# Routed experts in three products of rounded high and low parts, and a rearranged last feed-forward

## What was changed

The routed experts' weights get float32r high parts (rounded by ScalarE) and low parts (the rest, by GpSimd): four experts in the last group of the shared experts, four in the first tile steps. Each float32 product of a tile becomes three float32r products: high by high, high by low, low by high. The tile's own rows and hidden rows are rounded by ScalarE and their low parts made by VectorE; ScalarE takes over the copy of the result. Every expert gets at least one tile, so tile j needs no expert after j. The number of tiles stays 72. In the last feed-forward, two column operations go from VectorE to GpSimd and three to ScalarE, and TensorE's up product is cut in halves with the down product between them.

```diff
             def tile_up(j, b):
...
+                    if j < E:
+                        pe.wait_ge(w_lo, 2 * NS + 2 * j + 1)
                     seen(pe, T["xT"], j, 1, 1, NT)
                     for k in range(KD):
-                        mm = pe.matmul(PS[:, b], exT[:, b, k, :], w13_sb[:, bass.ds(e, 1), k, :].rearrange("p a n -> p (a n)"),
-                                       start=(k == 0), stop=(k == KD - 1))
+                        hi = w13_hi[:, bass.ds(e, 1), k, :].rearrange("p a n -> p (a n)")
+                        lo = w13_lo[:, bass.ds(e, 1), k, :].rearrange("p a n -> p (a n)")
+                        pe.matmul(PS[:, b], exT_hi[:, b, k, :], hi, start=(k == 0), stop=False)
+                        pe.matmul(PS[:, b], exT_hi[:, b, k, :], lo, start=False, stop=False)
+                        mm = pe.matmul(PS[:, b], exT_lo[:, b, k, :], hi, start=False, stop=(k == KD - 1))
...
             def tile_down(j, b):
...
                     for k in range(KI):
-                        mm = pe.matmul(PS[:, 4 + b, 0:D], ehT[:, k, :], w2_sb[:, bass.ds(e, 1), k, :].rearrange("p a n -> p (a n)"),
-                                       start=(k == 0), stop=(k == KI - 1))
+                        pe.matmul(PS[:, 4 + b, 0:D], ehT_hi[:, k, :], hi, start=(k == 0), stop=False)
+                        pe.matmul(PS[:, 4 + b, 0:D], ehT_hi[:, k, :], lo, start=False, stop=False)
+                        mm = pe.matmul(PS[:, 4 + b, 0:D], ehT_lo[:, k, :], hi, start=False, stop=(k == KI - 1))
...
             pe.wait_ge(M["routed"], 1)
-            pe.wait_ge(exp_in, 2 * E * 16)
...
             for s in range(-6, SEQ + 2):
-                ffn_up(s + 1)
+                ffn_half(s + 1, 0)
                 p_turn(s - 1)
+                ffn_down(s - 2)
+                ffn_half(s + 1, 1)
                 if s % 2:
                     q_turn((s - 1) // 2 + 2)
-                ffn_down(s - 2)
...
+            def weights_hi_routed(e):
+                nc.scalar.copy(w13_hi[:, e], w13_sb[:, e]).then_inc(w_hi, 1)
+                nc.scalar.copy(w2_hi[:, e], w2_sb[:, e]).then_inc(w_hi, 1)
...
             def shared_step(g, b):
+                if g == G - 1:
+                    act.wait_ge(exp_in, 2 * E * 16)
+                    act.wait_ge(scattered, 16 * TOP * SEQ)
+                    act.wait_ge(S["xT_psum"], G * KD)
                 for n in range(NS * KI):
+                    if g == G - 1:
+                        weights_hi_routed(n)
...
             def tile_step(j, b):
+                if j + 3 < E - HI_IN_ROWS:
+                    weights_hi_routed(HI_IN_ROWS + j + 3)
+                hidden_copy(j)
                 tile_copy(j + 3, 1 - b)
-                hidden_copy(j)
+                tile_result(j - 1, 1 - b)
                 tile_tanh(j + 2, b)
...
(GpSimd, behind the row scatters)
+            for e in range(E):
+                pool.wait_ge(w_hi, 2 * NS + 2 * e + 1)
+                pool.tensor_tensor(w13_lo[:, e], w13_sb[:, e], w13_hi[:, e].bitcast(F32), ALU.subtract).then_inc(w_lo, 1)
+                pool.wait_ge(w_hi, 2 * NS + 2 * e + 2)
+                pool.tensor_tensor(w2_lo[:, e], w2_sb[:, e], w2_hi[:, e].bitcast(F32), ALU.subtract).then_inc(w_lo, 1)
...
             def ffn_center(q):
+                    pool.tensor_scalar(fvar[:, b, :], fmv[:, b, :, 1], 1.0, EPS, ALU.mult, ALU.add)
+                    pool.tensor_scalar(fminus[:, b, :], fmv[:, b, :, 0], -1.0, 0.0, ALU.mult, ALU.add).then_inc(F["var"], 1)
...
+            def fscales(q):
+                    nc.scalar.mul(fgate[:, c, :], fstep[:, c, :], winv[:, 0:1])
+                    nc.scalar.mul(fup[:, c, :], fstep[:, c, :], winv[:, 1:2])
+                    nc.scalar.mul(ffloor[:, c, :], finv[:, q % 2, :], floor_scale[:, 0:1]).then_inc(F["scales"], 1)
...
(VectorE)
+            def tile_low(j, b):
+                    dve.tensor_tensor(exT_lo[:, b].rearrange("p k n -> p (k n)"), PS[:, 2, 0:D],
+                                      exT_hi[:, b].rearrange("p k n -> p (k n)").bitcast(F32), ALU.subtract).then_inc(T["xT"], 1)
+            def hidden_low(j):
+                    dve.tensor_tensor(ehT_lo[:].rearrange("p k n -> p (k n)"), PS[:, 3, 0:INTER],
+                                      ehT_hi[:].rearrange("p k n -> p (k n)").bitcast(F32), ALU.subtract).then_inc(T["hT"], 1)
             def tile_step(j, b):
+                hidden_low(j)
+                tile_low(j + 3, 1 - b)
                 tile_hidden(j + 2, b)
-                tile_result(j, b)
...
-                    dve.tensor_scalar(fminus[:, b, :], fmv[:, b, :, 0], -1.0, None, ALU.mult)
-                    dve.tensor_scalar(fvar[:, b, :], fmv[:, b, :, 1], EPS, None, ALU.add).then_inc(F["var"], 1)
...
-                    dve.tensor_scalar(fgate[:, c, :], fstep[:, c, :], winv[:, 0:1], None, ALU.mult)
-                    dve.tensor_scalar(fup[:, c, :], fstep[:, c, :], winv[:, 1:2], None, ALU.mult)
-                    dve.tensor_scalar(ffloor[:, c, :], finv[:, b, :], wscale[:, 1:2], EPS, ALU.mult, ALU.mult).then_inc(F["scales"], 1)
```

More of the change, by code:

```diff
@@ L109, in build @@
         gate = sb("gate", [P, TOP, SEQ])
-        w13_sb = sb("w13_sb", [P, E, KD, 2 * INTER])
-        w2_sb = sb("w2_sb", [P, E, KI, D])
+        with ExitStack() as raw_:
+            w13_sb = sb("w13_sb", [P, E, KD, 2 * INTER], at=raw_)
+            w2_sb = sb("w2_sb", [P, E, KI, D], at=raw_)
+        w13_lo = sb("w13_lo", [P, E, KD, 2 * INTER], F32R)
+        w2_lo = sb("w2_lo", [P, E, KI, D], F32R)
         sw13_hi = sb("sw13_hi", [P, NS, KD, 2 * INTER], F32R)
@@ L119, in build @@
         winv = sb("winv", [P, 4])
+        floor_scale = sb("floor_scale", [P, 1])
         with ExitStack() as t_:
@@ L148, in build @@
             mrstd = sb("mrstd", [P, GS], at=m_)
[L149 to L181, removed]
+            with ExitStack() as n_:
+                mxn = sb("mxn", [P, SEQ, D], at=n_)
+                with ExitStack() as a_:
+                    mxT = sb("mxT", [P, 2, KD, GT], at=a_)
+                    qT = sb("qT", [P, 2, KD, P], at=a_)
+                    k_pair = sb("k_pair", [P, 2, KD, 2, P], at=a_)
+                    prob = sb("prob", [P, 2, H, P], at=a_)
+                    rmax = sb("rmax", [P, H], at=a_)
+                    rden = sb("rden", [P, H], at=a_)
+                    oraw = sb("oraw", [P, 4, P], at=a_)
+                    onrm = sb("onrm", [P, D], at=a_)
+                    oT = sb("oT", [P, KD, P], at=a_)
+                    with ExitStack() as a0_:
+                        record = sb("record", [P, RING, REC], at=a0_)
+                        logT = record[0:E, (SEQ - RING) % RING, :].rearrange("p (b n) -> p b n", b=2)
+                    with ExitStack() as a1_:
+                        stats = sb("stats", [P, 6], at=a1_)
+                        mv = sb("mv", [P, 4, 2], at=a1_)
+                        varp = sb("varp", [P, 2], at=a1_)
+                        rstd = sb("rstd", [P, 2], at=a1_)
+                        xn = sb("xn", [P, D], at=a1_)
+                        xT = sb("xT", [P, KD, P], at=a1_)
+                        kv = sb("kv", [P, 2, 2 * D], at=a1_)
+                        V = sb("V", [P, 2, H, SLOT], at=a1_)
+                        yrow = sb("yrow", [P, 2, TOP, D], at=a1_)
+                with ExitStack() as s_:
+                    mxT_hi = sb("mxT_hi", [P, 2, KD, GT], F32R, at=s_)
+                    hT_hi = sb("hT_hi", [P, 2, KI, GT], F32R, at=s_)
+                    hT_lo = sb("hT_lo", [P, 2, KI, GT], F32R, at=s_)
+                    hid = sb("hid", [P, 2, GT], at=s_)
+                    sw13_lo = sb("sw13_lo", [P, NS, KD, 2 * INTER], F32R, at=s_)
+                    mxT_lo = sb("mxT_lo", [P, 2, KD, GT], F32R, at=s_)
+                    sw2_lo = sb("sw2_lo", [P, NS, KI, D], F32R, at=s_)
@@ L215, in build @@
             raw2 = w2_sb[:, 2 + NS * 2:2 + NS * 3]
-            assert 2 + NS * 3 == E
+            assert 2 + NS * 3 == E and NS * KI == E // 2
             with ExitStack() as e_:
+                w2_hi = sb("w2_hi", [P, E, KI, D], F32R, at=e_)
+                w13_hi = sb("w13_hi", [P, E, KD, 2 * INTER], F32R, at=e_)
                 ex = sb("ex", [P, 2, D], at=e_)
-                exT = sb("exT", [P, 2, KD, P], at=e_)
+                exT_hi = sb("exT_hi", [P, 2, KD, P], F32R, at=e_)
+                exT_lo = sb("exT_lo", [P, 2, KD, P], F32R, at=e_)
                 etanh = sb("etanh", [P, 2, INTER], at=e_)
@@ L224, in build @@
                 eh = sb("eh", [P, 2, INTER], at=e_)
-                ehT = sb("ehT", [P, KI, P], at=e_)
+                ehT_hi = sb("ehT_hi", [P, KI, P], F32R, at=e_)
+                ehT_lo = sb("ehT_lo", [P, KI, P], F32R, at=e_)
                 ey = sb("ey", [P, 2, D], at=e_)
+            HI_IN_ROWS = E // 2
         with ExitStack() as f_:
@@ L277, in build @@
         w_hi, w_lo = sem("shared_w_hi"), sem("shared_w_lo")
```

(82 more changed lines are left out.)

## The computation

```python
# first layer: routed experts
for e in range(N_EXPERTS):
    gate_e = jnp.sum(jnp.where(idx == e, weights, 0.0), axis=1)
    h = jax.nn.silu(xt @ w1[e].T) * (xt @ w3[e].T)
    y = y + gate_e[:, None] * (h @ w2[e].T)
# second layer: feed-forward of inner width 1024
def _act_quant(x):
    scale = 127.0 / jnp.clip(jnp.max(jnp.abs(x), axis=-1, keepdims=True), 1e-05)
    xq = jnp.clip(jnp.round(x * scale), -128.0, 127.0) / scale
    return x + jax.lax.stop_gradient(xq - x)
def _bitlinear(x, w):
    return jnp.einsum('bsi,oi->bso', _act_quant(x), _weight_quant(w))
gate = jax.nn.silu(_bitlinear(x, w_gate))
up = _bitlinear(x, w_up)
return _bitlinear(gate * up, w_down)
```

## Baseline

| | |
|---|---|
| time, median of 3 | 1328.84 us (1327.9 to 1329.53) |
| the profiled execution | 1328.43 us, span 1326.5 us, mean granted clock 0.97 |
| 612 to 830 us (routed experts) | of 218.0: PE 217.1, DVE 84.1, ACT 73.2, POOL 0; clock 0.99 |
| 510 to 612 us (shared experts) | of 102.0: PE 96.1, DVE 51.3, ACT 28.3, POOL 39.9; clock 1.00 |
| 1165 to 1311 us (last feed-forward) | of 146.0: PE 113.0, DVE 133.9, ACT 73.9, POOL 78.5; clock 1.00 |
| ACT copy 128x512 f32 to float32r | 0.59 us |
| POOL subtraction 128x1024 and 128x512, float32r out | 2.37 and 1.29 us |
| the last of 64 row scatters | starts at 561.2 us |

### Profiler output for the unedited kernel

The page is one execution under the profiler, slowest core; times in us unless marked ns, Lnnn a source line. Parts: engine busy times, 40 slices in busy tenths (PEclk is TensorE's granted clock), DMA queues, the critical chain, the costliest instruction groups (busy, mean ns, idle before and its releaser), DMA issues.

```text
span 1326.5 us, 26122 instructions
## 1 busy us (share of the span) xinstructions
PE 1192.9 (90%) x9810; PEld 880.4 (66%) x9810; DVE 854.9 (64%) x1609; ACT 652.6 (49%) x1186; POOL 415.2 (31%) x539
## 2 busy tenths in 40 slices
PE   7999968999998889998999999489999999677776
PEld 4566637777776478885666666378888888445454
DVE  1532117899996664453333333389999998599996
ACT  2222228889885223222333333167777777455454
POOL 1110022332330247700000000656665653155553
PEclk9899979999999989999999999689999999999999
DMA  7332144446650122201222222201011100000001
GB/s 255 106 134 89 72 163 146 137 128 202 208 160 2 48 100 104 100 1 48 87 88 88 88 88 76 68 25 34 25 34 33 34 26 1 1 13 28 28 25 36
DMA packets 64329, 103.86 MB, mean 78 GB/s; under 512 B 9104, under 2 KB 47680, under 8 KB 63696
## 3 DMA queue, kind: packets, MB, share of 16 engines
q1 hardware_dynamic: 50800, 58.14, 13.3%
q0 software_dynamic: 13408, 44.05, 10.5%
HBM read 60.22 MB, written 41.94 MB: 77 GB/s over the span
## 4 chain that ended last, share of the span: by engine, by line
PE 74%; DVE 10%; ACT 6%; issue 5%; POOL 2%; DMA 1%; SPq 1%; POOLq 0%; DVEq 0%; ACTq 0%
PE banks L973 9%; PE banks L802 7%; PE banks L983 5%; PE banks L810 5%; PE banks L760 4%; PE banks L844 4%; PE banks L831 4%; PE banks L634 4%; PE banks L625 3%; PE banks L819 2%; DVE fp L1732 2%; PE banks L657 2%; PE banks L908 2%; PE banks L906 2%; PE banks L907 2%
## 5 line engine op out<-in xcount | busy, mean ns | idle before, releaser
L1430 DVE TENSOR_REDUCE rmax<-banks 128x16 f32<-128x2048 f32 x64 | 146.6, 2291 | 57.6 <-PE banks L760 57.5
L503 POOL DMA_INDIRECT yrow<-placed_y,place x64 | 63.7, 995 | 289.6 <-DMA placed_y<-ey 273.7
L802 PE MATMUL banks<-ident,prob 128*128 128x128 f32 x1024 | 140.0, 280 | 15.3 <-ACT prob L1110 11.7
L1110 ACT COPY prob<-banks 128x512 f32<-128x512 f32 x256 | 138.0, 591 | 19.7 <-PE banks L802 19.2
L1437 DVE TENSOR_TENSOR prob<-banks,rmax 128x2048 f32<-128x2048 f32 x64 | 146.4, 2287 | 1.1
L973 PE MATMUL banks<-w_sb,exT 128*128 x288 | 137.3, 600 | 0.6 <-ACT exT L1232 0.6
L802 PEld LDWEIGHTS banks<-ident,prob 128*128 128x128 f32 x1024 | 112.9, 142 | 29.3 <-ACT prob L1110 18.8
L1137 ACT ACTIVATE prob<-prob 128x2048 f32<-128x2048 f32 x64 | 122.7, 1918 | 18.9 <-DVE prob L1437 18.9
L1667 DVE SCALAR_TENSOR_TENSOR eact<-etanh,banks 128x256 f32<-128x256 f32 x72 | 30.3, 421 | 135.2 <-ACT etanh L1244 135.2
L1025 PE MATMUL banks<-wgu_q,fxT 128*128 128x512 bf16 x256 | 67.7, 390 | 34.7 <-DVE fp L1732 33.4
L983 PEld LDWEIGHTS banks<-w_sb,ehT 128*128 128x128 f32 x288 | 54.6, 190 | 38.8 <-issue 35.0
(11 more groups left out here) (216 smaller groups left out, 2726.7 us busy)
## 6 DMA issues: line engine op xcount, KB each, us to landing
placed_x<-zeros SPq DMA_DIRECT2D x8, 1152.0 KB
ex<-placed_x SPq DMA_DIRECT2D x72, 128.0 KB, 2.1
placed_y<-ey SPq DMA_DIRECT2D x72, 128.0 KB, 1.7
qkv_table<-trec SPq DMA_DIRECT2D x16, 512.0 KB, 2.6
w_sb<-in_w SPq DMA_DIRECT2D x10, 512.0 KB, 4.4
wst<-in_w_gu POOLq DMA_DIRECT2D x4, 1024.0 KB, 6.1
out<-resid SPq DMA_DIRECT2D x32, 128.0 KB, 1.7
w_sb<-in_w SPq DMA_DIRECT2D x10, 256.0 KB, 4.8
```

What stands on the lines that cost most here:

```text
L503: pool.indirect_dma_start(yrow[:, b, c, :], None, placed_y, bass.IndirectOffsetOnAxis(ap=place[:, s, c:c + 1].bitcast(U32), axis=0))\
L802: mm = pe.transpose(PS[:, 4 + r % 2, c * P:(c + 1) * P], prob[:, b, 4 * r + c, :], ident[:])
L1110: nc.scalar.copy(prob[:, b, 4 * r:4 * r + 4, :].rearrange("p a n -> p (a n)"), PS[:, 4 + r % 2, :]).then_inc(a["pT"], 1)
L1430: dve.tensor_reduce(rmax[:], sc, AX.X, ALU.max).then_inc(a["rmax"], 1)
```

## On the chip

The edit saved 2.8% of the run time.

The changed kernel takes 1290.58 us (1289.18 to 1293.75) against 1328.77 us, a ratio of 0.9718 with a 95% interval of 0.9703 to 0.9732: 38 us faster. The gain comes from two stages, about half from each.

The account below looks back on a forecast made before the run. The prediction took TensorE to bound the routed experts and VectorE the last feed-forward: 1328.8 - 37 (tiles) + 9 (6 splitting, 3 missed overlap) - 14 (feed-forward) = 1287 us, range 1271 to 1307.

Parts of the forecast that it names:

- 28 were forecast: Routed experts: 37 us off over 72 tiles, less 6 us for splitting and 3 us for tiles not overlapping.
- the pace of the products: Routed tiles: three float32r products start within 0.68 us at 512 columns, 0.35 at 256; 2.06 us replaces 2.58 a tile.
- The way for the slower end: Routed tiles: dynamically addressed float32r products follow at full length, 4.0 us a tile, near 1420 us; chance of slower 0.04.
- The longer way to the down product: Routed tiles: ScalarE copy near 0.38 us, then VectorE subtraction near 0.42, just fits under the next up product's 1.36 us.
- a tile of about 2.5 us: Routed experts: new tile length after 0.52 us off each tile, 37 us over 72 tiles, transposes as they were.
- anything that doesn't overlap: Routed experts: allowance of 3 us for tiles that don't overlap as hoped.
- the splitting of the weights: Last shared group and first tiles: 6 us allowed for ScalarE's rounding (about 1.8 us an expert) and GpSimd's 3.66 us an expert.
- the feed-forward: Last feed-forward: 0.8 to 1.1 us a pair, 13 to 18 us over 16 pairs, 14 us after new GpSimd waiting.
- the 0.31 us: Last feed-forward: placing the down product earlier takes up to 0.31 us of wait.
- The wait for GpSimd that was allowed for: Last feed-forward: some new waiting on GpSimd, subtracted from the 13 to 18 us to give 14 us.
- the two 0.40: Last feed-forward, a pair: about 0.40 us from two operations moved to GpSimd, 0.40 from three moved to ScalarE.

## Looking back

### Why the prediction came out right in total, and where its steps missed

The prediction was 1287 us (1271 to 1307) and the time is 1290.6 us. That the total holds is in part luck, because two misses nearly cancel: the routed experts brought 18.8 us where 28 were forecast, and the last feed-forward 19.8 us where 14 were.

**The main cause.** Two things make the kernel 38 us faster. With the routed experts' change alone it took 1310.4 us against 1329.2 us before: a tile went from 3.03 to 2.74 us, since three float32r products take 0.69 us at 512 columns and one float32 product 0.86. The rearranged feed-forward brought the rest, 1310.4 to 1290.6 us: a pair of sequences went from 9.97 to 8.74 us.

**Right: the pace of the products.** The forecast took the spacing of the shared experts' float32r products, 0.23 us at 512 columns and about 0.12 at 256, for the tiles. Eleven of a tile's twelve products keep it. The way for the slower end, products that follow each other at their full record lengths of 0.39 and 0.28 us because their addresses are dynamic, did not happen. The longer way to the down product (ScalarE's copy of the hidden rows, then VectorE's subtraction) fits, as forecast: in the changed kernel the low part is ready at 701.64 us and the down product starts at 702.20.

**Wrong: a tile of about 2.5 us.** The forecast counted what TensorE's array has to stream, and nothing for its instruction queue. A tile has two loads of the expert's number, each 0.30 to 0.55 us with a register operation and a check behind it, and eight steps of address arithmetic. Before, that hid under float32 products of 0.86 and 0.43 us each. The new products are shorter, the queue's work is larger, and the first up product of each tile starts 0.2 us late. With the expert of each tile fixed at build time, which leaves out the choice by the router, the kernel took 1279.3 us against 1290.6 us and the first product fell from about 0.42 to 0.23 us: 11 us for the queue, where the forecast had 3 us for anything that doesn't overlap. With one load of the number a tile in place of two it took 1286.0 us, so the number of loads is only part of it. By that kernel's trace, when the queue gets ahead it stops at the wait for the low part of the hidden rows, and the work that it still has to do behind that wait is late again. How the remaining 7 us divide between that wait and the address arithmetic stays open.

The Trainium skill ("TensorE: Matmul & The Clock Gate", section "Part 2: What happens when you issue a matmul") says that TensorE pulls a weight load ahead of a matmul in flight when the array's row groups don't conflict or the load goes to the background weight buffer. The trace agrees within a run of products: the first weights of the down product load at 704.68 us, 0.23 us ahead of their product. Ahead of the first up product the load comes late: it starts at 703.42 us, 0.28 us after the transposes in front of it start, and 0.11 us after them with the expert fixed.

**Wrong in size: the splitting of the weights.** 6 us were allowed for it. From the last addition of the shared experts to the first up product it is 4.8 us (610.0 to 614.9) where it was 4.2 (608.1 to 612.3). Most of ScalarE's rounding and GpSimd's subtractions lie under the load and the transposes of the first rows, which took that time already, and under the last shared group, where ScalarE mostly waits. The rest shows in the first tiles: their up products start 3.0, 3.5 and 3.7 us apart where later ones take 2.7, in part at a lower clock, and in the third step the chain holds the rounding of an expert's weights for 0.62 us (at 622.02) ahead of the copy of the hidden rows. In all that is under 3 us.

**Wrong in size: the feed-forward.** The forecast added the parts up: 0.40 us a pair for the small operations on one or two columns that went from VectorE to GpSimd, 0.40 for those that went to ScalarE, and up to 0.31 for a wait of VectorE for TensorE's down product, less some waiting for GpSimd; 14 us in all. With both parts changed a steady pair gains 1.23 us, but either alone gives far less: with the operations moved alone a pair gains 0.38 us, with the new order of TensorE alone 0.42. In odd steps TensorE's old chain (half up product, two sets of transposes, down product, 3.3 us behind VectorE's product) was as binding as VectorE's own work. Taking work from VectorE there only made its addition wait for the down product, 0.75 us where it had been 0.31. With the down product ahead of the second half of the up product, the moved operations are worth 0.81 us a pair (9.55 to 8.74). That is why they alone were worth 3 us of time (5.5 us in this stage), the order alone 9 and both 20. The forecast read the 0.31 us as the worth of the order. It was only what was left of that chain's length behind VectorE's work. The new order also shortens the last three pairs, where nothing but that chain was left, by 4.2 us by itself.

The wait for GpSimd that was allowed for did not come: its normalization ended at 1209.62 us, just as VectorE's maximum over it began at 1209.65. But GpSimd does hold VectorE at another place, before and after, which the forecast left out. The first two lines are the kernel before, the last two the changed one:

```profile
1225.75 1.11 POOL L585 TENSOR_SCALAR fpq<-fp,fpinv 128x1024 f32<-128x1024 f32 x1 [1.63 <-DVE fpinv L1745]
1226.27 0.62 DVE L1716 TENSOR_SCALAR fstep<-ftop 128x2 f32<-128x2 f32 x1
...
1209.72 1.11 POOL L602 TENSOR_SCALAR fpq<-fp,fpinv 128x1024 f32<-128x1024 f32 x1
1210.37 0.49 DVE L1779 TENSOR_SCALAR fstep<-ftop 128x2 f32<-128x2 f32 x1
```

VectorE's operation on two columns (fstep) ends about 0.02 us after GpSimd's operation on 1024 columns in 14 of 16 pairs in both kernels. It takes mostly 0.62 us before and 0.49 after; in the two pairs without that GpSimd operation beside it, it takes 0.17. So some 0.4 us a pair is waiting. After the change the operation starts later in GpSimd's, which gives 0.13 us a pair. With the two 0.40 and the 0.31 that makes the 1.23 us within rounding. Why VectorE is held there stays open.

### What to carry to other kernels

When products get shorter, add up the instruction queue of TensorE as well as its array: loads of registers and address arithmetic that were hidden under long float32 products come out under short ones. The sign is one product a loop whose weight load starts late behind the matmul before it, with nothing but its own address to wait for. A wait in the timeline is a lower bound of what the chain behind it holds: where two chains in a loop are nearly equally long, shortening either alone gives little, so price the pair of changes together and list which chain is longest after each. Look too for a small operation that lasts longer than others of its size and ends each time with an operation of another engine. And a sum that comes out can still hide two misses; undoing one part at a time shows them.

### What the runs showed of the hardware

- Loading the expert's number from the on-chip tile into a TensorE register takes 0.30 to 0.55 us in the queue, with a register operation of 0.15 us and a check behind it; each address costs an operation of 0.03 to 0.05 us, and such entries start about 0.12 us apart.
- A float32r product of 512 columns paces at 0.23 us and one of 256 at 0.12 us, with dynamic moving operands as with fixed ones; a float32 product of 512 columns held the chain for 0.86 us (1.72 us for two).
- A VectorE operation on two columns that took 0.17 us alone took 0.36 to 0.62 us with a GpSimd operation on 128x1024 elements beside it, and ended about 0.02 us after it, in 14 of 16 pairs of each kernel.
- With only four transposes between 609.2 and 614.9 us, ahead of the first tile, TensorE's first twelve up products ran 0.43 us apart in place of 0.23, the first at 0.79, in a stretch with a granted clock of 0.86 (605 to 630 us, at 1.2 GHz for a part of it); the kernel before had a like start there, with its first four records in 3.67 us in place of 1.72 and a clock of 0.93 in the same stretch.
